# Layer norms by one inverse root of ScalarE and one scan of VectorE, in a tower of four layers

**Profiler page.** The page is one execution under the profiler, slowest core; times in us unless marked ns, Lnnn a source line. Parts: engine busy times, 40 slices in busy tenths (PEclk is TensorE's granted clock), DMA queues, the critical chain, the costliest instruction groups (busy, mean ns, idle before and its releaser), DMA issues.

```text
span 771.9 us, 16067 instructions
## 1 busy us (share of the span) xinstructions
PE 686.1 (89%) x6493; PEld 521.9 (68%) x6493; DVE 357.5 (46%) x1060; ACT 255.9 (33%) x639; POOL 133.1 (17%) x100
## 2 busy tenths in 40 slices
PE   9988869898866698989988999999985998999996
PEld 6665658795533355765755578988964556999885
DVE  3328640005999876567759651111126762111113
ACT  1332334552633404462593222222210121222221
POOL 2000200001199900113050040000040030000004
PEclk9999989999999999999999999999997999999999
DMA  9960179915455230000000869999318037899913
GB/s 315 394 225 0 36 246 384 391 72 208 141 133 153 65 124 0 1 2 0 1 0 1 346 231 382 365 355 378 142 55 332 30 133 243 329 385 363 356 44 93
DMA packets 30932, 143.85 MB, mean 186 GB/s; under 512 B 4624, under 2 KB 16720, under 8 KB 24336
## 3 DMA queue, kind: packets, MB, share of 16 engines
q1 hardware_dynamic: 23888, 132.86, 46.6%
q0 software_dynamic: 2240, 5.90, 2.4%
q10 hardware_dynamic: 4736, 4.13, 1.6%
HBM read 133.15 MB, written 9.71 MB: 185 GB/s over the span
## 4 chain that ended last, share of the span: by engine, by line
PE 55%; DVE 17%; issue 10%; DMA 7%; POOL 5%; ACT 4%; SPq 1%; DVEq 0%; POOLq 0%; ACTq 0%
PE PS L556 52%; DVE arena L2037 4%; DMA y_slots<-arena 2%; POOL arena L1519 2%; PE PS L615 2%; DMA arena<-bc_scratch 1%; DMA arena<-y_slots,posu 1%; DMA x_slots<-XH,posu 1%; POOL arena L1532 1%; PE PS L579 1%; DVE stats L1600 1%; DVE stats L1593 1%; POOL arena L1545 1%; DVE arena L2162 1%; DMA arena<-w_tok 1%
## 5 line engine op out<-in xcount | busy, mean ns | idle before, releaser
L556 PE MATMUL PS<-arena 128*64 128x64 f32 (+4 forms) x3060 | 244.0, 265 | 11.7 <-DVE arena L2165 3.1
L556 PEld LDWEIGHTS PS<-arena 128*64 128x64 f32 (+1 forms) x3060 | 207.4, 155 | 39.4 <-issue 14.9
L556 PE MATMUL PS<-warm 128*128 128x512 bf16 (+2 forms) x425 | 97.8, 364 | 15.4 <-DVE rs L1584 14.1
L1823 DVE TENSOR_TENSOR arena<-arena,PS 128x384 f32<-128x384 f32 (+1 forms) x66 | 26.9, 407 | 178.4 <-ACT arena L1201 178.4
L556 PEld LDWEIGHTS PS<-warm 128*128 128x128 bf16 (+1 forms) x425 | 38.8, 102 | 56.9 <-DVE rs L1584 17.3
L1519 POOL DMA_INDIRECT arena<-y_slots,posu x25 | 23.6, 945 | 308.6 <-DMA y_slots<-arena 301.9
L1201 ACT ACTIVATE arena<-PS 128x384 f32<-128x384 f32 (+1 forms) x66 | 27.3, 414 | 131.9 <-PE PS L556 131.8
L1532 POOL TENSOR_TENSOR arena<-arena 128x1152 f32<-128x1152 f32 x16 | 56.3, 3521 | 35.4 <-DVE arena L2037 35.4
L556 PE MATMUL PS<-arena,ident 128*128 128x512 f32 (+1 forms) x128 | 38.0, 440 | 21.5 <-POOL arena L1532 21.5
L556 PE MATMUL PS<-arena,wsh 128*64 128x64 f32 (+3 forms) x680 | 50.5, 249 | 2.7 <-ACT arena L1193 2.1
L1506 POOL DMA_INDIRECT x_slots<-XH,posu x25 | 24.1, 965 | 163.6 <-DVE posu L1762 156.9
(11 more groups left out here) (304 smaller groups left out, 937.2 us busy)
## 6 DMA issues: line engine op xcount, KB each, us to landing
arena<-w_moe SPq DMA_DIRECT2D x24, 2176.0 KB, 10.1
arena<-w_moe SPq DMA_DIRECT2D x9, 2052.0 KB, 10.7
wsh<-w_moe SPq DMA_DIRECT2D x8, 2176.0 KB, 10.1
arena<-bc_scratch SPq DMA_DIRECT2D x32, 288.0 KB, 3.8
wsh<-w_moe SPq DMA_DIRECT2D x3, 2052.0 KB, 10.7
y_slots<-arena ACTq DMA_DIRECT2D x19, 128.0 KB, 9.2
wx<-w_moe SPq DMA_DIRECT2D x1, 2176.0 KB, 17.7
wx<-w_sh SPq DMA_DIRECT2D x1, 2176.0 KB, 8.8
```

Of the source, the lines that this page charges most:

```text
L556: return nc.tensor.matmul(out_, l, r, start=start, stop=stop, skip_group_check=True)
L1823: ins = v.tensor_tensor(firsts(hid_b[x][:, 0:full], n_), firsts(sg_s[x][:, 0:full], n_), firsts(PS[:, 2 * x + 1, 0:full], n_), ALU.mult)
```

**Old kernel.**

- median of 3 runs: 775.46 us (774.1 to 775.47)
- span of the profiled execution: 771.9 us
- PE busy: 686.1 us (89%)
- DVE busy: 357.5 us (46%)
- ACT busy: 255.9 us (33%)
- chain that ended last: PE, DVE, issue: 55%, 17%, 10%
- ScalarE's roots (line 1138): 19, 4.1 us busy, and 7 table loads of 1.28 us
- idle products (`warm`): 425, 97.8 us busy

**Task.**

```python
def _layernorm(x, axis=-1, eps=1e-05):
    m = jnp.mean(x, axis=axis, keepdims=True)
    v = jnp.var(x, axis=axis, keepdims=True)
    return (x - m) / jnp.sqrt(v + eps)
...
h = tok(x)
h = h + attn0(_layernorm(h))      # recurrence, then a layer norm of its own
h = h + ffn0(_layernorm(h))       # RMS norm first; 8 experts, the best one
h = h + attn1(_layernorm(h))      # selective scan, then a layer norm of its own
h = h + ffn1(_layernorm(h))       # 4 experts, best two, a layer norm behind either product
h = h + attn2(_layernorm(h))
h = h + ffn2(_layernorm(h))       # 8 experts, best two, and a shared one
h = h + attn3(_layernorm(h))      # complex linear recurrence
h = h + ffn3(_layernorm(h))       # 7 experts, best two, and a shared one
```

**Modification.** ScalarE computes the inverse root itself (`Abs_reciprocal_sqrt`), with the epsilon as its bias, and writes it three times beside each other. VectorE meanwhile writes -0.5 times the variance plus epsilon, and one scan of 20 to 30 elements (product, then sum, from element to element) is the Newton step and, in the experts of ffn1, also the product with mean and weight. The second norm of ffn0's input is folded into one root by a scale and an epsilon of its own. The aggregation of statistics comes once for all tiles and itself signals `var_ready`. In `collect`, the sums from PSUM of all tiles are added behind the first tile's row, and each later tile's statistics follow its row. Idle products behind `var_ready` are two instead of five.

```diff
+BOTH_SCALE, BOTH_EPS = 1.0 + RMS_EPS, LN_EPS * RMS_EPS
...
         mv = sb("mv", [TT, NT, 2])
-        rs = sb("rs", [TT, NT, 6])
-        dev = sb("dev", [TT, NT])
+        root_mul, root_add, root = ([sb(f"{x}{n}", [TT, NT, n]) for n in (4, 5, 6)] for x in ("root_mul", "root_add", "root"))
+        root_eps = sb("root_eps", [TT, 2])
...
                     pe.wait_ge(sem("var_ready"), root)
-                    idle_products(5, bank)
+                    idle_products(2, bank)
...
-            keep_warm(6, root=4)
+            keep_warm(6, root=3)
...
 
-            def square_root(times=1):
-
-                for _ in range(times):
+            def inverse_root(kind=0, twice=False, times=1):
+
+                for i in range(times):
                     roots[0] += 1
                     act.wait_ge(sem("var_ready"), roots[0])
-                    nc.scalar.activation(dev[:, :], rs[:, :, 0], ACT.Sqrt).then_inc(sem("dev_ready"), 1)
+                    both = twice and i == times - 1
+                    nc.scalar.activation(root_mul[kind][:, :, 1:4], mv[:, :, 1:2].to_broadcast([TT, NT, 3]), ACT.Abs_reciprocal_sqrt,
+                                         bias=root_eps[:, int(both):int(both) + 1], scale=BOTH_SCALE if both else 1.0)\
+                        .then_inc(sem("root_ready"), 1)
...
                             act.wait_ge(sem("e1_t"), 3 * e)
                         n_ = TILE_N[j]
                         ins = nc.scalar.activation(n1[0:n_, j, :], PS[0:n_, j // 2, (j % 2) * D:(j % 2 + 1) * D],
-                                                   ACT.Identity, bias=nmr1[0:n_, j:j + 1], scale=r1[0:n_, j:j + 1])
...
                         if f >= 2:
                             act.wait_ge(sem("e1_add"), 3 * (f - 2) + j // 2 + 1)
                         n_ = TILE_N[j]
                         ins = nc.scalar.activation(eu[0:n_, f % 2, j, :], PS[0:n_, 4 + j // 2, (j % 2) * D:(j % 2 + 1) * D],
...
 
-            def rsqrt(dst, var, eps):
-
-                x, y, a = rs[:, :, 0], rs[:, :, 1], rs[:, :, 2]
+            def tile_stats(src, j):
+                mark(v.bn_stats(tile(stats, j), src))
+
+            def variances():
+
+                join()
                 roots[0] += 1
-                v.tensor_scalar(x, var, eps, None, ALU.add).then_inc(sem("var_ready"), 1)
-                dve.wait_ge(sem("dev_ready"), roots[0])
-                link(v.reciprocal(y, dev[:, :]))
-                link(v.tensor_tensor(a, y, y, ALU.mult))
-                link(v.scalar_tensor_tensor(a, a, -0.5, x, ALU.mult, ALU.mult))
-                link(v.scalar_tensor_tensor(dst, a, 1.5, y, ALU.add, ALU.mult))
-
-            def tile_stats(src, j):
-                v_in = src
-                link(v.bn_stats(tile(stats, j), v_in))
-                mark(v.bn_aggr(tile(mv, j), tile(stats, j)))
+                for j in range(NT):
+                    ins = v.bn_aggr(tile(mv, j), tile(stats, j))
+                ins.then_inc(sem("var_ready"), 1)
+
+            def half_variance(kind=0, both=False):
+
+                dve.wait_ge(sem("var_ready"), roots[0])
+                mark(v.tensor_scalar(root_add[kind][:, :, 0], mv[:, :, 1], -0.5 * (BOTH_SCALE if both else 1.0),
+                                     -0.5 * (BOTH_EPS if both else LN_EPS), ALU.mult, ALU.add))
+
+            def newton(kind=0):
+
+                join()
+                dve.wait_ge(sem("root_ready"), roots[0])
+                flat = lambda x: x[:, :, :].rearrange("p j n -> p (j n)")
+                return v.tensor_tensor_scan(flat(root[kind]), flat(root_mul[kind]), flat(root_add[kind]), 0.0, ALU.mult, ALU.add)
 
             def all_stats(x):
 
                 join()
                 for j in range(NT):
-                    mark(v.bn_stats(tile(stats, j), tile(x, j)))
-                join()
+                    tile_stats(tile(x, j), j)
+                variances()
+
+            def norm_to_xh():
+
                 for j in range(NT):
-                    mark(v.bn_aggr(tile(mv, j), tile(stats, j)))
-
-            RSTD = rs[:, :, 3]
-
-            def norm_to_xh(rstd=None):
-
-                for j in range(NT):
-                    v.tensor_scalar(tile(XH, j), tile(H, j), tile(mv, j)[:, 0:1], tile(rs, j)[:, 3:4], ALU.subtract, ALU.mult)\
+                    v.tensor_scalar(tile(XH, j), tile(H, j), tile(mv, j)[:, 0:1], tile(root[0], j)[:, 3:4], ALU.subtract, ALU.mult)\
                         .then_inc(sem("xh_ready"), 1)
 
-            def layer_norm_h():
-                join()
-                rsqrt(RSTD, mv[:, :, 1], LN_EPS)
+            def layer_norm_h(both=False):
+
+                half_variance(0, both)
+                link(newton())
                 norm_to_xh()
...
             def collect(name, choices, uses):
 
-                for j in range(NT - 1):
+                for j in range(NT):
                     collect_tile(name, j, choices, uses)
-                for q, (j, n) in enumerate(PAIRS):
-                    if n == 1:
-                        collect_tile(name, j, choices, uses)
-                    if name == "ffn0":
-                        tile_in(2 * NT, j)
-                    else:
-                        dve.wait_ge(sem("joined"), min(j + 2, NT))
-                    ins = v.tensor_tensor(pair(H, q), pair(H, q),
-                                          PS[0:TILE_N[j], (4, 6, 7)[q], 0:n * D].rearrange("p (j d) -> p j d", d=D), ALU.add)
-                    if name == "ffn0" and n == 1:
-                        ins.then_inc(sem("side_added"), 1)
-                        dve.wait_ge(sem("side_added"), 1)
-                    else:
-                        link(ins)
-                    for i in range(j, j + n):
-                        tile_stats(tile(H, i), i)
+                    if j == 0:
+                        for q, (j0, n) in enumerate(PAIRS):
+                            if name == "ffn0":
+                                tile_in(2 * NT, j0)
+                            else:
+                                dve.wait_ge(sem("joined"), min(j0 + 2, NT))
+                            ins = v.tensor_tensor(pair(H, q), pair(H, q),
+                                                  PS[0:TILE_N[j0], (4, 6, 7)[q], 0:n * D].rearrange("p (j d) -> p j d", d=D),
+                                                  ALU.add)
+                            if name == "ffn0" and n == 1:
+                                ins.then_inc(sem("side_added"), 1)
+                                dve.wait_ge(sem("side_added"), 1)
+                            else:
+                                mark(ins)
+                        join()
+                    tile_stats(tile(H, j), j)
+                variances()
 
...
+            mark(v.memset(root_eps[:, 0:1], LN_EPS))
+            mark(v.memset(root_eps[:, 1:2], BOTH_EPS))
+            for kind in range(3):
+                mark(v.memset(root_mul[kind][:, :, :], 0.0))
+                mark(v.memset(root_add[kind][:, :, :], 0.0))
+            join()
+            for kind in range(3):
+                mark(v.memset(root_add[kind][:, :, 2], 1.5))
...
-                rsqrt(RSTD, mv[:, :, 1], LN_EPS)
+                half_variance()
                 for j in range(NT):
                     mark(v.scalar_tensor_tensor(tile(TMP, j), tile(TMP, j), tile(mv, j)[:, 0:1], row(scale_row)[0:TILE_N[j]],
                                                 ALU.subtract, ALU.mult))
-                join()
+                link(newton())
                 for j in range(NT):
-                    mark(v.scalar_tensor_tensor(tile(H, j), tile(TMP, j), tile(rs, j)[:, 3:4], tile(H, j), ALU.mult, ALU.add))
+                    mark(v.scalar_tensor_tensor(tile(H, j), tile(TMP, j), tile(root[0], j)[:, 3:4], tile(H, j), ALU.mult, ALU.add))
                 all_stats(H)
...
 
-            join()
-            rsqrt(RSTD, mv[:, :, 1], LN_EPS)
-            link(v.tensor_tensor(rs[:, :, 4], RSTD, RSTD, ALU.mult))
-            link(v.tensor_tensor(rs[:, :, 4], rs[:, :, 4], mv[:, :, 1], ALU.mult))
-            rsqrt(rs[:, :, 5], rs[:, :, 4], RMS_EPS)
-            link(v.tensor_tensor(RSTD, RSTD, rs[:, :, 5], ALU.mult))
-            norm_to_xh()
...
-            def product_norm(ready, e, bank, scale, shift, done, weight=None):
+                if stats_too:
+                    variances()
+
+            def product_norm(ready, e, bank, done, weight=None):
 
                 for j in range(NT):
                     dve.wait_ge(sem(ready), 3 * e + j // 2 + 1)
-                    mark(v.bn_stats(tile(stats, j), PS[0:TILE_N[j], bank + j // 2, (j % 2) * D:(j % 2 + 1) * D]))
-                join()
-                for j in range(NT):
-                    mark(v.bn_aggr(tile(mv, j), tile(stats, j)))
-                join()
-                rsqrt(scale[:, :], mv[:, :, 1], LN_EPS)
+                    tile_stats(PS[0:TILE_N[j], bank + j // 2, (j % 2) * D:(j % 2 + 1) * D], j)
+                variances()
```

(64 more changed lines are left out.)

**Forecast.** The prediction took a serial chain at each norm, with TensorE running only idle products, to bound the kernel. Savings at norms, unlinked statistics and collections summed to 14.2 us, giving 761.3 us, range 756.5 to 766.

**Effect.** Run time went down by 1.6%.

The changed kernel takes 764.59 us (median of 4 runs, 762.75 to 765.71) against 775.04 before (774.1 to 775.47; one run more than in the table of the kernel before). The ratio of the two is put at 0.9844, with a 95% interval of 0.9812 to 0.9875; the two medians alone give 0.9865. The profiled execution is the one of 762.75 us, with a span of 760.9 us against 771.9; it is the fastest of the four, so differences read from it come out large by a microsecond or so. Medians from here on leave out two executions in the slow state, one of the kernel before (991.79 us, granted clock 0.654) and one of a changed kernel (891.23 us, 0.749), where all others have 0.98 or 0.99.

What follows compares the result with a forecast made beforehand.

Steps and rivals of the forecast that it cites:

- the main cause: At each norm, one root on ScalarE and one short scan remain of the serial chain, mostly shortening the span.
- Per norm: From variance step to first normalized tile: root and scan take 0.45 us with gaps instead of 1.29, 0.8 us less.
- The first norm: The norm at the kernel's start, ahead of attn0: the saving per norm counts in full, 0.8 us.
- a danger at ten norms: ScalarE loads its table on the chain at each of ten norms, 1.28 us each, giving back some 12.8 us.
- ffn0's pair of norms: Layer 0's second pair: idle products hold the first transpose until about 74.6 instead of 76.61, so 2.0 us of 3.6.
- ffn0's collection: New order: sums precede the second tile's row, statistics end about 184.5 us against 185.28, 0.8 us less.
- ffn2's collection: New order: last gather issued at 579.78, variance ready some 1.5 us after its row, against 586.32; 2.4 us less.
- the contrary case: Lower TensorE clock behind norms gives back some 4 us, table loads 12.8; ends at 778 us; chance of slower 0.03.
- the stage behind attn3's transposes: From attn3 to ffn3: root and unlinked statistics save 0.8 us before ffn3, whose idle products then end last.
- the one behind ffn2's: From ffn2 to attn3: 3.2 us less, 2.4 from the collection's new order and 0.8 from the root.
- those behind attn0's and ffn0's: Attn0 to ffn0: 2.0 us less at the pair of norms; ffn0 to attn1: 1.6 less, from collection and root.
- The stage of attn1 to ffn1: The two norms of layer 1's branch and of its residual give 1.7 us together.

**Why the direction and the main cause were right, and the size 3.7 us too large.**

**The main cause.** The prediction said that a serial chain binds the norms, and that one root and one scan instead of six linked steps shorten it. That holds: with the square root, the reciprocal and the linked Newton step put back alone, the kernel took 772.04 us against 764.59, so some 7.5 of the 10.45 us are the root's; with five idle products on either side it was 771.90 against 765.22, or 6.7 us. One kernel's time moves by a microsecond or two between sets of runs. Set against the kernel before of the same set, the root comes to 6.8 us with two idle products and 5.6 with five, so 5.6 to 7.5 is the range to keep, over half of the gain. With two idle products up to 1.9 us of it are TensorE's clock in attn3, and not the chain itself. Fewer idle products are not the cause: with five instead of two and all else changed the kernel took 765.22 us. From the variance to the first normalized tile it takes 0.65 us instead of 1.29.

**Per norm the forecast was 0.8 us less; it was 0.64.** The estimate of 0.45 us for one root and one scan was short: the root takes 0.31, the scan 0.20, and the gaps around them make it 0.65, which leaves 0.64 of 1.29.

**The first norm got slower; the step that failed.** The forecast gave it 0.8 us of gain, and from the start to its first transpose it took 22.75 us instead of 21.77. The new root there waits for its constants and for the variance, and the 1.28 us table load went behind the wait for the variance, on the chain. With the wait for the constants moved to an earlier instruction, the time from the aggregation to the first transpose fell from 2.49 to 1.14 us. The prediction named the table load only as a danger at ten norms; it came anew at this one alone. (At ffn1's first expert it stands on the chain in both kernels, at 301.81 us before and 297.62 after.) The other 0.3 us of the stage come from a later aggregation. The Trainium skill ("ScalarE: Activation LUTs", section "Step-by-step: what each stage is for") says that the compiler puts the load right before the instruction that needs the table, and ("What ACT_TABLE_LOAD costs") that it takes about 1283 ns and some 1380 ns of drain more. The trace agrees with the place and with the 1283 ns; of the drain it shows nothing here, as the root starts 0.02 us behind the load.

**ffn0's pair of norms: right.** The forecast was that a loop of idle products, begun before VectorE was done, sets the first transpose, and that only 2.0 of 3.6 us are gained. The tile is written from 74.26 us on, and the first transpose is at 76.18. From the first norm's transposes to these the kernel gained 1.41 us in the trace of the changed kernel and 2.16 in the one with the first norm's wait moved. The difference of 0.75 us is a single pause of TensorE in a step of the recurrence, from 50.05 to 50.84 us, that no semaphore ends; with the old root put back there is one of 0.60 us at the same place, and in the other executions none.

**ffn0's collection: the size right, the reason wrong.** 0.8 us was forecast from the new order. The stretch from the first gather to the aggregate fell by 0.9 us, from 12.92 to 12.02, but with the old order put back it was 11.84. What is left for the gain is the statistics, no longer linked one to another and aggregated once; that was not run by itself. The stage as a whole gained 1.0 us of 1.6: the root gave 0.5 instead of 0.8, and the trace of the changed kernel took 0.4 us longer to the first gather.

**ffn2's collection: right.** 2.4 us were forecast, and it fell by 2.54, from 6.51 to 3.97 us behind the last gather. The old order put back took 5.93, so the order is worth 2.0 us and, by the same reckoning, the statistics the rest.

**The clock of TensorE was left out of the sum, and cut both ways.** It was named only in the contrary case. Ahead of attn1 it brought a gain. The timeline there of the kernel before, TensorE:

```profile
185.50 1.28 PE L556 MATMUL PS<-warm 128*128 128x512 bf16 x5 [2.31 <-DVE rs L1584]
187.04 0.69 PE L579 MATMUL PS<-ident,XH 128*128 128x128 f32 x2 [0.26 <-DVE XH L1610]
```

and of the changed kernel:

```profile
184.33 0.61 PE L555 MATMUL PS<-warm 128*128 128x512 bf16 x2 [1.25 <-DVE mv L1591]
185.58 0.44 PE L578 MATMUL PS<-ident,XH 128*128 128x128 f32 x2 [0.64 <-DVE XH L1617]
```

In the kernel before TensorE's granted clock fell to 1.2 GHz near 186.6 us, after 2.31 us of idleness, and was back at 2.4 near 190.0. In the changed kernel TensorE stood idle for 1.25 us, and the transposes ran at the higher level, as they did in all seven profiled executions of the changed kernel and its variants, the ones with the old root among them: from the first of them to the first product of the scan's projections it takes 2.27 us instead of 3.53, so 1.26 us more were gained than the sum had, and not by the root. Ahead of attn3 the reverse holds. The timeline of the changed kernel, TensorE:

```profile
576.26 1.03 PE L555 MATMUL PS<-warm 128*128 128x512 bf16 x2 [7.38 <-DVE mv L1591]
577.35 0.69 PE L578 MATMUL PS<-ident,XH 128*128 128x128 f32 x2
...
581.03 2.18 PE L555 MATMUL PS<-XT,wlru_s 128*128 128x288 f32 x8 [0.24 <-ACT XT L1160]
```

and of the kernel before:

```profile
586.55 2.31 PE L556 MATMUL PS<-warm 128*128 128x512 bf16 x5 [10.09 <-DVE rs L1584]
588.66 0.64 PE L579 MATMUL PS<-ident,XH 128*128 128x128 f32 x2
...
591.33 2.91 PE L556 MATMUL PS<-XT,wlru_s 128*128 128x288 f32 x11 [0.35 <-ACT XT L1157]
```

In the changed kernel, behind 7.4 us of idleness and two products, the clock came back only 3.1 us after the first transpose; in the kernel before, behind 10.1 us and five products, 0.7 us after it. So the transposes now run at 1.2 GHz, and it is 3.68 us to the first product instead of 2.67. That takes 1.0 us of what was saved ahead of them, and from attn3's first transpose to ffn3's it took 0.29 us more where 0.8 us of gain was forecast.

**ffn2's experts took back 1.4 us.** From ffn2's first transpose to the first gather it took 140.93 us against 139.57. One pause of TensorE, 1.06 us from 512.5 us on, that no instruction's semaphore ends, makes up most of it. No weight block lands at its end: the landings next to it are at 507.66 and 514.55 us. A packet of the instruction queue was under way until 512.1 us, but that it set the pause is not shown. In the seven profiled executions of the changed kernel and its variants the stretch took 140.6 to 144.9 us, each with such a pause of 1.1 to 2.8 us, where the one of the kernel before has none. Whether the change has a part in that, or the one execution of before was a quick one, stays open.

In sum: 14.2 us forecast and 11.0 in the traces (10.45 in the medians). The first norm missed by 1.8 us, the stage behind attn3's transposes by 1.1, the one behind ffn2's by 0.8, and those behind attn0's and ffn0's by 0.6 each (the pause in the recurrence is all of the former). The stage of attn1 to ffn1 came out 1.0 us better than its forecast, for its clock.

**What to carry to other kernels.**

Where a small serial chain stands between two stages, count instructions on it: six linked ones of 0.17 to 0.21 us became a root and a scan, and 18 norms gave some 6 to 7 of 775 us. Before a function's first use behind a wait, see where its table load stands: a second wait ahead of the function put 1.28 us on the chain, and an earlier place for that wait took them off it. When a chain gets shorter, see what else starts on its own clock, here a loop of idle products that ended 1.5 us later than the norm, and set idle work anew for each place instead of one number for all.

**What the runs showed of the hardware.**

In single executions, the time until TensorE's clock came back ahead of attn3 did not go with the idle gap alone. With the old root, an idle gap of 7.5 us and two idle products, it was at 2.4 GHz only 9.2 us after the first of them, and attn3 took 27.0 us. With the same gap (7.47 us) and five idle products it was there some 4.5 us after the first, and attn3 took 24.86. With the new root and two products it also came back early (4.2 us, a gap of 7.38, attn3 24.45), but with the old order of the collections as well it took 9.6 us (a gap of 9.3, attn3 26.45). In the four executions with five products it took 2.8 to 5.4 us, at gaps of 7.4 to 10.1 us. What makes the difference with two the runs don't show.

The table load behind the wait took 1.28 us, and the root followed it 0.02 us later. A scan of 20 to 30 elements on 128 partitions took 0.20 to 0.22 us, hardly more than an instruction of 5 elements (0.17), so the extra products for mean and weight in the experts' norms cost next to nothing there; the two instructions of 0.16 us that prepare them run while ScalarE forms the root.
